# Decoder layer on one core: a projection step moved to GpSimd, loads moved between queues, first steps of cross attention reordered

**Trace summary.** How to read it: one execution, slowest core, us unless ns; L and a number is a source line. 1 busy time by engine, 2 the same in 40 slices (tenths; PEclk the granted TensorE clock), 3 DMA queues, 4 the chain that set the end, 5 groups by cost and what they waited for, 6 DMA issues and landing times. The chain is left out here.

```text
span 907.6 us, 15876 instructions
## 1 busy us (share of the span) xinstructions
PE 803.5 (89%) x5384; PEld 363.3 (40%) x5384; DVE 718.6 (79%) x2018; ACT 575.2 (63%) x736; POOL 240.9 (27%) x285
## 2 busy tenths in 40 slices
PE   7958649999999999999999998889998988868695
PEld 4533213333333333333333342455454544443263
DVE  2869967899999999999999953565788675679797
ACT  2542236776766776676676668465687775549884
POOL 2000012122311222112311144422233321229066
PEclk9977758999999999999999999888899898979799
DMA  7566245221123221222221322787686664212023
GB/s 256 168 194 208 75 121 156 85 92 45 49 86 97 74 72 52 77 69 74 74 73 49 108 69 76 180 209 178 176 202 171 173 163 130 80 71 93 0 82 105
DMA packets 79514, 102.46 MB, mean 113 GB/s; under 512 B 26693, under 2 KB 57802, under 8 KB 76362
## 3 DMA queue, kind: packets, MB, share of 16 engines
q1 hardware_dynamic: 77514, 101.21, 38.0%
q10 hardware_dynamic: 1920, 0.25, 0.2%
HBM read 62.19 MB, written 34.54 MB: 107 GB/s over the span
## 5 line engine op out<-in xcount | busy, mean ns | idle before, releaser
L1329 ACT ACTIVATE tl_probs<-tl_scores_ps 128x1024 f32<-128x1024 f32 (+1 forms) x320 | 283.4, 939 | 148.0 <-PE tl_scores_ps L1085 147.8
L672 DVE CUSTOM_DVE_ANT_0 sa_unused<-sa_mx_ps,sa_mask 128x512 bf16<-128x512 f32 (+3 forms) x512 | 222.5, 485 | 26.8 <-PE sa_mx_ps L650 23.2
L650 PE MATMUL sa_mx_ps<-sa_k_aug,sa_q_aug 96*128 96x512 bf16 (+3 forms) x768 | 217.2, 343 | 23.8 <-DVE sa_part_max L672 11.9
L1085 PE MATMUL tl_scores_ps<-sa_q_aug,sa_k_aug 98*128 98x512 bf16 (+3 forms) x768 | 175.0, 330 | 9.8 <-SPq L855 6.2
L676 DVE TENSOR_REDUCE sa_part_max<-sa_mx_ps 128x1 f32<-128x512 f32 x256 | 164.3, 684 | 16.6 <-PE sa_mx_ps L650 15.8
L1539 POOL TENSOR_SCALAR_AFFINE_SELECT tl_probs<-tl_probs 128x512 f32<-128x512 f32 x128 | 79.6, 634 | 310.6 <-ACT tl_probs L1329 310.4
L1101 PE MATMUL tl_u_ps<-tl_probs,sa_v_aug 128*32 128x512 f32 (+3 forms) x1536 | 157.7, 498 | 1.0 <-POOL tl_probs L1539 0.7
L650 PEld LDWEIGHTS sa_mx_ps<-sa_k_aug,sa_q_aug 96*128 96x128 bf16 x768 | 66.6, 98 | 190.0 <-DVE sa_part_max L672 89.5
L1085 PEld LDWEIGHTS tl_scores_ps<-sa_q_aug,sa_k_aug 98*128 98x128 bf16 x768 | 67.6, 99 | 60.4 <-ACT tl_probs L1329 12.4
L1382 ACT ACTIVATE tl_probs<-tl_scores_ps 77x1024 f32<-77x1024 f32 x64 | 64.9, 1014 | 35.6 <-PE tl_scores_ps L1167 35.6
L1101 PEld LDWEIGHTS tl_u_ps<-tl_probs,sa_v_aug 128*32 128x32 f32 x1536 | 33.6, 108 | 65.6 <-issue 55.9
(11 more groups left out here) (171 smaller groups left out, 1038.8 us busy)
## 6 DMA issues: line engine op xcount, KB each, us to landing
u_self<-tl_u_sb SPq DMA_DIRECT2D x32, 256.0 KB, 2.2
q_parts<-pj_parts SPq DMA_DIRECT2D x8, 768.0 KB, 3.8
sa_q_aug<-q_parts SPq DMA_DIRECT2D x16, 384.0 KB
xq_parts<-tl_parts SPq DMA_DIRECT2D x8, 768.0 KB, 4.4
sa_q_aug<-xq_parts SPq DMA_DIRECT2D x16, 384.0 KB, 5.8
pj_xT<-in_xT SPq DMA_DIRECT2D x8, 512.0 KB, 5.1
sa_q_aug<-q_parts SPq DMA_DIRECT2D x16, 256.0 KB
residual<-in_x SPq DMA_DIRECT2D x8, 512.0 KB, 4.2
```

Source lines behind the costliest of these rows:

```text
L650: mm = pe.matmul(self.mx_ps[:, at_bank % self.NMAX, at:at + w], self.q_aug[0:ROWS, g, h, c * P:(c + 1) * P], self.k_aug[0:ROWS, g, k0:k0 + ...
L672: last = nc.vector.tensor_tensor_reduce(self.unused[:, at_bank % self.NMAX, at:at + w], scores_in, self.mask[:, TH - w:TH], 1.0, -3.0e38, ...
L1085: mm = pe.matmul(scores_ps[:, x, y, at:at + w], k_self[0:ROWS + 2, g, kb * P:(kb + 1) * P], q_self[0:ROWS + 2, g, 2 * x + y, half * TH + q ...
L1329: nc.scalar.activation(probs[:, (g * NU + u) % NBUF, 2 * x:2 * x + 2, 0:w], scores_ps[:, x, :, 0:w], ACT.Exp, scale=QK_SCALE).then_inc(sel ...
```

**Starting point.**

- runs: 917.49, 914.63, 908.10 us; median 914.63 us
- profiled execution: 909.7 us, span 907.6 us, mean granted clock 0.925
- TensorE busy: 803.5 us (89%)
- VectorE busy: 718.6 us (79%)
- ScalarE busy: 575.2 us (63%)
- GpSimd busy: 240.9 us (27%)
- VectorE, 75 to 125 us: 48.88 us busy of 50
- VectorE, 125 to 150 us: 12.62 us busy of 25
- TensorE, 600 to 650 us: 44.62 us busy of 50, granted clock 0.80 and 0.86
- TensorE, 650 to 700 us: 48.17 us busy of 50, granted clock 1.00

**Task.**

```python
q = rotary((x @ Wq + bq) heads); k = rotary((x @ Wk + bk) heads); v = x @ Wv + bv
scores = where(causal, q @ k.T / sqrt(16), -inf)
x = layernorm(x + softmax(scores) @ v @ Wo + bo)          # self attention
x = layernorm(x + softmax(q2 @ k2.T / 4) @ v2 @ Wo2.T + bo2)   # cross attention, k2 and v2 from the context
def qlinear(a, w, b):                                     # whole numbers, one scale for each tensor
    sa, sw = max|a| / 127, max|w| / 127
    return (round(a / sa) @ round(w / sw).T + b) * (sw * sa)
x = layernorm(x + qlinear(gelu(qlinear(x, w1, b1)), w2, b2))
```

**Change tried.** The third parts of the projection's queries and keys are made by GpSimd in a loop of its own. The loads of x from the fourth half on are issued by ScalarE's queue, behind ScalarE's taking of the half three earlier. SyncE issues `att.load` of the first three groups behind the store of v of the same half, no longer ahead of it. At the entry of cross attention the first half of `project_out("o_f", 3)` stands ahead of the maxima and its second half behind the first cross scores; each step's maxima are followed at once by a transpose, the turn and the split; VectorE makes `third_part(1)` ahead of the maxima; SyncE loads the second guard ahead of the second half's queries, and `load_f_inv(3)` ahead of `store_parts(0)`. The first weight of feed-forward (w1) is loaded in self attention, five groups from its end.

```diff
--- before.py
+++ after.py
@@ -224,6 +224,12 @@
                              v_st[:, u].rearrange("p g k w -> p g (k w)")).then_inc(v_stored[u], 16)
                 if n == N - 2:
                     att.load_guard(sp, 0, 0)
+                if n in (2, 3, 4):
+                    for half in range(2):
+                        sp.wait_ge(v_stored[half], 16)
+                        sp.wait_ge(q_stored[half], 16)
+                        sp.wait_ge(k_stored[half], 16 * NT)
+                    att.load(sp, scratch, 0, n - 2)
                 sp.wait_ge(p3_done, n + 1)
                 sp.dma_start(scratch["q_parts"][b, :, :, :, :, :, u * TH:(u + 1) * TH].rearrange(
                     "s a g j h t -> (g j h) (s a) t"),
@@ -261,14 +267,6 @@
                              (io["identity"], ident)):
                 sp.dma_start(dst.ap(), src).then_inc(ctx_in, 16)
             for n in range(N):
-                if n + 3 < N:
-                    load(n + 3)
-                if n in (2, 3, 4):
-                    for u in range(2):
-                        sp.wait_ge(v_stored[u], 16)
-                        sp.wait_ge(q_stored[u], 16)
-                        sp.wait_ge(k_stored[u], 16 * NT)
-                    att.load(sp, scratch, 0, n - 2)
                 store(n)
                 if n == CTX_AFTER + 2:
                     sp.wait_ge(xk_p3, 1)
@@ -366,9 +364,16 @@
                     last = nc.scalar.activation(k_blk[:, u, blk], k_rot[:, u], ACT.Copy)
                 last.then_inc(k_p2_done, 1)
 
+            def load(n):
+                act.wait_ge(v_done, n - 2)
+                nc.scalar.dma_start(xT[:, n % 3], io["xT"].rearrange("(c p) (n t) -> n p c t", p=P, n=N)[n]
+                                    ).then_inc(x_in[n % 3], 16)
+
             act.wait_ge(bias_in, 3 * 16)
             for n in range(N):
                 take(n)
+                if n + 3 < N:
+                    load(n + 3)
                 if n >= 1:
                     second_parts(n - 1)
                 first_parts(n)
@@ -398,6 +403,18 @@
             pool.wait_ge(att.mask_set, 2)
             pool.memset(att.k_aug[ROWS:ROWS + 2, :, :], -1.0).then_inc(att.consts_set, 1)
 
+            def third_parts(n):
+                u = n % 2
+                pool.wait_ge(p2_done, n + 1)
+                nc.gpsimd.tensor_tensor(parts[:, u, 2], rot[:, u], parts[:, u, 1], ALU.subtract).then_inc(p3_done, 1)
+                pool.wait_ge(k_p2_done, n + 1)
+                nc.gpsimd.tensor_tensor(k_blk[:, u, 5], k_rot[:, u], k_blk[:, u, 3], ALU.subtract
+                                        ).then_inc(k_p3_done, 1)
+
+            pool.wait_ge(att.consts_set, 1)
+            for n in range(N):
+                third_parts(n)
+
         @block.vector
         def _(dve):
             def products(n):
@@ -430,14 +447,6 @@
                 nc.vector.tensor_tensor(k_rot[:, u], k_rot[:, u], k_blk[:, u, 0], ALU.subtract
                                         ).then_inc(k_rest_done, 1)
 
-            def third_parts(n):
-                u = n % 2
-                dve.wait_ge(p2_done, n + 1)
-                nc.vector.tensor_tensor(parts[:, u, 2], rot[:, u], parts[:, u, 1], ALU.subtract).then_inc(p3_done, 1)
-                dve.wait_ge(k_p2_done, n + 1)
-                nc.vector.tensor_tensor(k_blk[:, u, 5], k_rot[:, u], k_blk[:, u, 3], ALU.subtract
-                                        ).then_inc(k_p3_done, 1)
-
             def take_values(n):
                 u = n % 2
                 dve.wait_ge(v_done, n + 1)
@@ -484,8 +493,6 @@
                 if n == FIRST_WITH:
                     dve.wait_ge(att.mask_set, 2)
                 maxima(done, done + third)
-                if n >= 1:
-                    third_parts(n - 1)
                 if n == CTX_AFTER:
                     dve.wait_ge(ctx_in, 6 * 16)
                     context_values()
@@ -496,7 +503,6 @@
                 if n == CTX_AFTER + 2:
                     context_third()
                 maxima(done + third, UP_TO[n])
-            third_parts(N - 1)
 
         running.close()
         return m.sems
@@ -833,7 +839,7 @@
 
         banks = [("o_f", 0, 0), ("o_f", 0, 1), ("o_f", 1, 0), ("o_f", 1, 1), ("t_f", 0, 0), ("t_f", 0, 1),
                  ("q_f", 0, 0), ("q_f", 0, 1), ("t_f", 1, 0), ("t_f", 1, 1), ("q_f", 1, 0), ("q_f", 1, 1),
-                 ("o_f", 2, 0), ("o_f", 2, 1), ("t_f", 2, 0), ("t_f", 2, 1), ("o_f", 3, 0), ("o_f", 3, 1)]
+                 ("o_f", 2, 0), ("o_f", 2, 1), ("o_f", 3, 0), ("t_f", 2, 0), ("t_f", 2, 1), ("o_f", 3, 1)]
         for i in range(N + 3):
             banks += [("q_f", 2, c) if i == 0 else ("o_f", i + 4, c) for c in range(2) if i == 0 or half(i + 4)]
             banks += [("o_g", i - 2, c) for c in range(2) if half(i - 2) and i - 2 != LAST]
@@ -970,7 +976,13 @@
             sp.wait_ge(s["bias_moved"], 32)
             sp.dma_start(q_bias[:, :], scratch["xq_bias"]).then_inc(s["wq_in"], 16)
 
+            def load_weights(k, name, chunks):
+                sp.dma_start(w[k].rearrange("p (c n) -> p c n", c=chunks),
+                             io[name].rearrange("(c p) n -> p c n", p=P)).then_inc(s[f"w_in{k}"], 16)
+
             def group(b, g, after):
+                if after == 4:
+                    load_weights(0, "w1T", KC)
                 if after >= 3:
                     sp.wait_ge(self_pv, b * (NG * NU) + (g * NU + NBUF))
                     att.load(sp, scratch, *ahead(b, g, 3))
@@ -1008,8 +1020,8 @@
                         load_f_sums(n)
                 if after == 0:
                     load_f_u(3)
+                    load_f_inv(3)
                     store_parts(0)
-                    load_f_inv(3)
                     for a in range(2):
                         load_q(0, a)
                 store_self(b, g, 1)
@@ -1017,8 +1029,8 @@
             every_group(group)
             store_parts(1)
             load_guard(0)
+            load_guard(1)
             load_q(1, 0)
-            load_guard(1)
             load_q(1, 1)
 
             for i in range(N + 3):
@@ -1041,9 +1053,7 @@
                         for n in range(6, N):
                             load_f_sums(n)
                     if i == 0 and g == 1:
-                        for k, name, chunks in ((0, "w1T", KC), (1, "w2T", HC)):
-                            sp.dma_start(w[k].rearrange("p (c n) -> p c n", c=chunks),
-                                         io[name].rearrange("(c p) n -> p c n", p=P)).then_inc(s[f"w_in{k}"], 16)
+                        load_weights(1, "w2T", HC)
                     if i == 0 and g == 3:
                         sp.wait_ge(s["recip_f"], 3)
                         for n in range(6, N):
@@ -1268,15 +1278,13 @@
             every_group(group)
             pe.wait_ge(s["ones_set"], 1)
             pe.wait_ge(s["keys_in"], NG * 3 * 16)
+            project_out("o_f", 3, 0)
             for m in range(3):
                 for c in range(CH):
                     maxima(m, c)
-                if m >= 1:
-                    turn(m - 1)
-            for c in range(KC):
-                transpose("t_f", 2, c)
-            for a in range(2):
-                project_out("o_f", 3, a)
+                if m < 2:
+                    transpose("t_f", 2, m)
+                    turn(m)
             pe.wait_ge(s["wo_g_in"], 16)
             for i in range(N + 3):
                 for g in range(NG):
@@ -1293,6 +1301,8 @@
                                 project_last(OWN)
                             if step(m + 2):
                                 turn(m + 2)
+                            if m == 0:
+                                project_out("o_f", 3, 1)
                         if step(m + 3):
                             maxima(m + 3, 2 * x)
                             maxima(m + 3, 2 * x + 1)
@@ -1692,15 +1702,14 @@
             for a in range(2):
                 add_residual("f", 2, a)
             statistics("f", 2)
+            third_part(1)
             for m in range(3):
                 for c in range(CH):
                     maxima(m, c)
+                if m < 2:
+                    split(m)
                 if m == 0:
-                    third_part(1)
-                if m >= 1:
-                    split(m - 1)
-            for a in range(2):
-                add_residual("f", 3, a)
+                    add_residual("f", 3, 0)
             for i in range(N + 3):
                 for g in range(NG):
                     m = i * NG + g
@@ -1719,6 +1728,8 @@
                         if step(m + 3):
                             maxima(m + 3, 2 * x)
                             maxima(m + 3, 2 * x + 1)
+                        if m == 0 and x == 0:
+                            add_residual("f", 3, 1)
                         if x == 0 and (m == 0 or m == 4):
                             statistics("f", i + 3)
                         if g == 0 and i >= 1:
```

**After the run.** The edit saved 0.94% of the run time.

The changed kernel takes 906.46 us (median of 20 runs, 898.07 to 910.44) against 914.69 us for the kernel before (20 runs, 908.10 to 920.05), so the medians differ by 8.2 us. The ratio of the runs is 0.9906, 95% interval 0.9885 to 0.9926; taken of 914.69 us that is 8.6 us less (6.8 to 10.5). Its profiled execution took 903.97 us, that of before 909.7 us.

A forecast was written before the change was run, and what follows sets the result against it. The prediction took VectorE to bound the projection, without gaps between 75 and 125 us. Its terms, 4.5 + 2 + 4 + 2 = 12.5 us, were cut to 11.6 us for newly surfacing waits, giving 903 us, range 895 to 911.

The forecast's parts named there:

- VectorE's relief: In the projection, moving four third parts to GpSimd takes 6.5 us off VectorE; less slowing beside GpSimd, 4.5 us net.
- the end of the projection: The last third part needn't wait behind the last maxima, so the stores ending the stage begin about 2 us sooner.
- the earlier store of v: In the projection, issuing the store of v ahead of the first group's loads cuts VectorE's 7.59 us wait; counted 4 us.
- the entry of cross attention: Halving the projection of 5.49 us before the first cross scores and filling it into waits wins only TensorE's gaps: 2 us.
- The early weight load: Loading w1 early brings at most 1 us, since TensorE hardly waits for transfers there; counted as 0.
- The way to a slower end: GpSimd's third parts cost what they save; VectorE and TensorE wait at cross attention's entry: near 921 us; slower 0.05.

**Why the total came out right and the terms behind it did not.**

The time was forecast at 903 us (895 to 911) and came to 906.46 us, ratio 0.9906, a gain of 8.6 us. It lies in the range, but under the 1% that was held likelier (0.64 against 0.31). The sum behind it had four terms: 4.5 us by VectorE's relief, 2 us at the end of the projection, 4 us by the earlier store of v and 2 us at the entry of cross attention, 12.5 us in all, of which 11.6 us were taken. In the two traces relief and store together gave 1.6 us, the end of the projection 4.5 us and cross attention 1.0 us. So that the total came close is in part luck: a term too small by 2.5 us stood against three too large by 7.9 us together.

**The main cause.** The gain is in the main the move of the third parts (the subtractions that make the last of the three bf16 parts of queries and keys) to GpSimd. That move alone gave ratios of 0.9901 (0.9871 to 0.9931) and, on another chip, 0.9925 (0.9890 to 0.9960); the whole change 0.9906. With the third parts put back on VectorE and all else changed, the projection was as long as before (118.32 against 117.94 us from VectorE's first operation to the first scores of self attention; 111.85 us with the whole change), and the ratio was 0.9960. That kernel is still 3.7 us (1.6 to 5.8) below the one before, though its projection is no shorter, so by this run the move is worth 4.9 of the 8.6 us. No run says where the 3.7 us come from: the queues alone gave 0.9979 and cross attention with the early weight load 0.9991, and the intervals of both hold 1.

**The end of the stage (forecast 2 us): right in kind, twice as large.** The forecast let the last stores of k begin about 2 us sooner, since the last third part needn't stand behind the last maxima. The last third part used to stand behind the last maxima in VectorE's order, the last four stores of k (2.84 us to issue) behind it, and self attention behind those. On GpSimd it ran at 119.32 us, not at 127.11 us, and no longer held up either. The stores began at 122.10 us, not at 128.81 us. Of the 6.87 us by which the first scores of self attention came earlier, 2.41 us were there when VectorE began the last half's rests, the subtraction of the first part (116.95 against 119.36 us), and 4.46 us came behind that point. The forecast had the right chain but left out most of it: the third part's own 1.5 us on VectorE (127.11 to 128.65 us) and the 2.84 us to issue the stores both went. With that one operation put behind three of the last maxima on VectorE, without GpSimd, the kernel took 0.9968 of the time (0.9940 to 0.9996).

**VectorE's relief in the halves before (forecast 4.5 us): wrong.** The forecast took 1.6 us off each of four halves and gave 0.5 us back, by an operation that had taken 1.49 us in place of 1.21 us beside GpSimd. In fact the rotation of the keys, whose operands both lie in SBUF, took 2.35 us in place of 0.41 us in six of eight halves: it started 0.14 to 0.22 us behind GpSimd's third part and ended about 0.28 us behind it. That is 1.94 us lost for 1.62 us spared; VectorE did not fall behind all the same, since its waits of 0.69 and 0.34 us for TensorE in the sixth and seventh half of the kernel before went too. Ahead of the seventh half's third part, late in the stage, VectorE was only 0.94 us ahead, 0.78 us of which was its earlier start. The other 1.47 us of the 2.41 us above are that third part itself: in the last half the rotation was not held up (0.40 us). The Trainium skill says this in "SBUF — State Buffer", section "SBUF: two separate sides": the port pair that VectorE and GpSimd share is an exclusive lock, held for a whole instruction against a VectorE operation with two SBUF inputs. This trace agrees, with 0.41 and 2.35 us, in six halves. By that section of the Trainium skill whichever starts first has the pair; in the last half GpSimd's operation started first by 0.23 us and VectorE's took 0.40 us all the same, so the order of the starts in the profile does not settle it. Where VectorE's operations read PSUM (the maxima), GpSimd cost them nothing (678 ns without it, 679 ns beside it). The 1.49 us from which the forecast took its 0.5 us fit the same: that operation started at 566.17 us, while another GpSimd operation, not the one of 3.32 us that the forecast named, was running until 566.59 us.

```profile
565.37 1.22 POOL L1539 TENSOR_SCALAR_AFFINE_SELECT tl_probs<-tl_probs 128x512 f32<-128x512 f32 x2
```

VectorE's operation ended 1.07 us behind that one, as the rotation ended 0.28 us behind GpSimd's: in both, all but 0.13 to 0.14 us of the usual length came after GpSimd's end. So a short overlap had been read as a rate. This is worked out from one old row and was not tried by a run.

The block was not the only limit. When GpSimd was made to wait until the rotation was done, the rotation took 0.42 us again, and yet the first scores came only 0.8 us earlier (2.2 us from VectorE's first operation): VectorE then waited 6.08 us for maxima that TensorE could not make before the first group's loads had landed, and 1.80 and 1.63 us in the next two halves, where TensorE makes the next half's projection ahead of the maxima. VectorE's 48.88 busy us of 50 had hidden that TensorE's order was close behind as a bound.

**The store of v (forecast 4 us): the wait went, another took its place.** VectorE had waited 7.59 us for a store of v that stood in SyncE's queue behind the loads of the first group; the forecast counted 4 us for putting it ahead of them. The wait disappeared as forecast. But the same reordering sends the first group's loads later (46.48 us, not 42.88 us), and the first maxima need them: with the queues alone VectorE waited 4.63 us at the first maxima instead, the first scores came 0.7 us earlier, within the scatter, and the ratio was 0.9979 (0.9946 to 1.0012), which excludes neither 0 nor 4 us. The forecast named this in a half-sentence and left it out of the sum. The Trainium skill, "DMA: Bandwidth & Descriptors", section "Issuing engines are not separate DMA queues", says that transfers issued from several engines run on the same 16 DMA engines. No run here tests that by itself: with x on ScalarE's queue the two stores of q parts issued between 40 and 70 us landed 12.1 us after issue (median; 8.6 us before), but the two stores of v 4.5 us (10.1 us before). Beside GpSimd's third parts the traces give the reordering 2 to 3 us (113.89 and 114.77 us without it, 111.85 us with it), since these parts would otherwise come on top of the wait; the times of the two kernels (0.9925 and 0.9901 without it, 0.9906 with it) don't show it, so this part is open.

**Cross attention (forecast 2 us): 1 us in the trace, nothing to be seen in the times.** The forecast halved the projection ahead of the first cross scores and expected to win only TensorE's gaps, since TensorE keeps the work. The reason was right: beside the lead from the projection the first cross scores came 5.6 us earlier, the second only 1.0 us, since half of the projection now stands between them. With the old entry put back the ratio was 0.9883 (0.9845 to 0.9921), no worse. **The early weight load** was counted as 0; with the cross entry it made 0.9991 (0.9972 to 1.0009).

The way to a slower end that the forecast named, GpSimd beside VectorE costing as much as it saves (921 us), had that part of its mechanism right: it happened in the middle of the stage. It did not decide the time, because the end of the stage does not depend on it.

**What to carry to other kernels.**

When work moves from VectorE to GpSimd, look at which operations of VectorE will run beside it: here most of those with two SBUF inputs waited for the whole of GpSimd's instruction, and the maxima, which read PSUM, did not. Price a move by the last instruction of the stage first: what stands last in an engine's order, with stores and a barrier behind it, is worth its whole chain, while the same operation in the middle may be worth nothing. When a wait on one transfer is removed by reordering a queue, follow what was pushed back, and read who needs that next.

**What the runs showed of the hardware.**

- A VectorE operation of 0.41 us took 2.35 us when GpSimd's operation on SBUF (2.29 us) began 0.22 us ahead of it, in the fifth half. In the last half the order of start was the same, yet VectorE's took 0.40 us and GpSimd's 2.63 us. Rows of the changed kernel, first the fifth half, then the last:

```profile
47.18 1.22 DVE L436 TENSOR_TENSOR pj_rot<-pj_by 128x1024 f32<-128x1024 f32 x1
...
112.29 1.21 DVE L436 TENSOR_TENSOR pj_rot<-pj_by 128x1024 f32<-128x1024 f32 x1
113.19 2.63 POOL L409 TENSOR_TENSOR pj_parts<-pj_rot,pj_parts 128x1024 bf16<-128x1024 f32 x1 [14.59 <-ACT pj_parts L361]
113.42 0.40 DVE L439 TENSOR_TENSOR pj_k_rot<-pj_k_by 128x256 f32<-128x256 f32 x1
```

In both, VectorE's operation before it, also with two SBUF inputs, was still running when GpSimd's began (48.10 and 113.19 us): until 48.40 and 113.50 us. So that does not tell the two apart, and what decides who goes next is not shown. The same half came out this way in both runs with only the third parts moved (GpSimd's 2.63 us, VectorE's 0.41 and 0.40 us).

- GpSimd took 2.12 to 2.14 us, where no such operation of VectorE ran beside it, for the subtraction of two 128x1024 tiles that takes VectorE 1.21 us, and 0.67 us for the 128x256 one (0.41 us). Beside such operations they took up to 2.63 and 0.86 us.
- One profiled execution does not rank kernels to a few microseconds: from the end of self attention to the last cross scores it took 200 to 212 us in these kernels, also where that code was the same (202.6 us with the whole change, 212.0 us with GpSimd made to wait for the rotation).
